# Six fc pieces of the first shared block interleaved with the last block's attention, their weights split in place over the attention weights

## The diff under test

`closing` now holds six of the eleven fc pieces of the first shared block, as twelve groups of 12 matmuls, between the steps of the last block's attention. Their raw weights are loaded over W, Wk and A once these are no longer read, the high parts are written over Wq, Wv and B, and the low part replaces the raw weights in place. Pieces 0 and 1 are split in the last window, the others in `closing`; the first block's input is split in the last two windows, where the next block's input would be. ScalarE applies Silu to the fc groups between the softmax exponentials, and the six hidden tiles are kept, split, in buffers of the attention stage. The transposes of the probabilities go back to the score banks in `closing`, since the two projection banks now take the fc groups. In the shared stage the first block begins with two `proj`, then takes turns of `proj` and the five `fc` that are left, whose raw pieces are loaded behind the barrier; the two groups of routing steps follow pieces 7 and 8 in place of 4 and 6. The routed stage's loads of expert weights wait for the last stores of the shared stage. The same matmuls are made as before.

```diff
...
+EARLY_FC = 6
...
+        base = nc.sbuf_base
+        weight("Wq")
+        weight("Wv")
+        B_hi, B_lo = sb("B_hi", [P, D], F32R), sb("B_lo", [P, D], F32R)
+        weight("Wo")
+        K_odd = sb("KT1", [P, KD, BLK])[:]
+        x1 = [sb(f"x1_{i}", [P, D]) for i in range(2)]
+        xf = sb("xf", [P, 2, HALF])
+        assert nc.sbuf_base == base + 4 * KS * PIECE
+        weight("W")
+        weight("Wk")
         A_hi, A_lo = sb("A_hi", [P, KD, P], F32R), sb("A_lo", [P, KD, P], F32R)
-        B_hi, B_lo = sb("B_hi", [P, D], F32R), sb("B_lo", [P, D], F32R)
+        V = sb("V", [P, UNITS, 2, H // 2, 2 * DH])
+        Q_odd = sb("QT1", [P, KD, BLK])[:]
+        PT = [sb(f"PT{i}", [P, KD, P]) for i in range(2)]
+        xfT = sb("xfT", [P, KD, P])
+        assert nc.sbuf_base == base + 8 * KS * PIECE
+        keep["w_hi"] = nc.alloc_sbuf_tensor_at("s2_w_hi", [P, KS * PIECE], F32R, offset=base)
+        keep["w_lo"] = nc.alloc_sbuf_tensor_at("s2_w_lo", [P, KS * PIECE], F32R, offset=base + 4 * KS * PIECE)
+        keep["w_raw"] = nc.alloc_sbuf_tensor_at("s2_w_raw", [P, KS * PIECE], F32, offset=base + 4 * KS * PIECE)
+        p_hi, p_lo, p_raw = [keep[n][:].rearrange("p (k w) -> p k w", k=KS) for n in ("w_hi", "w_lo", "w_raw")]
...
-        def own_bank(jj, q, u):
-            return is_final(jj, q) and u > 0
-
-        def pt_bank(jj, q, u, half):
-
-
-            return DB[half][:] if own_bank(jj, q, u) else SB[:, 2 * half, :]
+        def is_shared(ii, p):
+            return isinstance(ii, int) and 2 * ii + p == NBLK
...
-                window((last, 1), (last, 0), None, u, (last, 0, u - 1))
+                window((last, 1), (last, 0), (last + 1, 0), u, (last, 0, u - 1))
...
-                def preload():
-
-                    sp.wait_ge(s_sc, NT - UNITS)
-                    sp.wait_ge(s_rope, 8 * NBLK)
-                    sp.wait_ge(s_xlo, KD * NBLK)
-                    sp.wait_ge(s_xfTst, 16 * UNITS)
-                    for u in range(UNITS):
-                        sp.dma_start(keep["rows"][u][:], a["xfT"][u]).then_inc(keep["s_xraw"][u], 16)
-                    for m in range(2):
-                        sp.dma_start(keep["big"][:, m * PIECE:(m + 1) * PIECE], a["shared_w"][m]).then_inc(keep["s_praw"][m], 16)
+                def piece(m):
+                    sp.dma_start(p_raw[:, m, :], a["shared_w"][m]).then_inc(s_piece[m], 16)
...
+                    if is_shared(*ahead) and u > 1:
+                        sp.wait_ge(s_dense, blk(*dense, GROUPS, QG))
+                        for m in (2 * u - 4, 2 * u - 3):
+                            piece(m)
...
+                def piece(m, after):
+                    act.wait_ge(s_piece[m], 16)
+                    act.wait_ge(s_dense, after)
+                    act.activation(p_hi[:, m, :], p_raw[:, m, :], ACT.Copy).then_inc(s_phi, 1)
+
+                def gated(m):
+                    act.wait_ge(s_fcg, 2 * m + 1)
+                    positive(act, s_flo, m - 1)
+                    act.activation(hid[m % 2][:], DB[0][:], ACT.Silu).then_inc(s_silu, 1)
+
+                def hidden(m):
+                    act.wait_ge(s_gated, m + 1)
+                    act.activation(keep["store"][m][0], hid[m % 2][:], ACT.Copy).then_inc(s_fhi, 1)
...
+                    if is_shared(*ahead) and u == UNITS - 1:
+                        piece(0, blk(*dense, GROUPS, VG))
+                        piece(1, blk(*dense, GROUPS, VG))
...
                 def closing(jj, q):
+                    done = blk(jj, q, GROUPS, GROUPS)
                     evict(jj, q, GROUPS - 1)
-                    for u in range(UNITS):
-                        if u:
-                            PTc(jj, q, u, 0)
-                            PTc(jj, q, u, 1)
-                            mix(jj, q, u - 1)
-                        if u + 1 < UNITS:
-                            exp(jj, q, u + 1, 0)
-                        mixT(jj, q, u - 1)
-                        oT(jj, q, u)
-                        router(jj, q, u - 1)
-                        if u + 1 < UNITS:
-                            exp(jj, q, u + 1, 1)
-                    mix(jj, q, UNITS - 1)
-                    mixT(jj, q, UNITS - 1)
-                    router(jj, q, UNITS - 1)
+                    mixT(jj, q, -1)
+                    oT(jj, q, 0)
+                    router(jj, q, -1)
+                    gated(0)
+                    exp(jj, q, 1, 0)
+                    exp(jj, q, 1, 1)
+                    hidden(0)
+                    mix(jj, q, 0)
+                    PTc(jj, q, 1, 0)
+                    PTc(jj, q, 1, 1)
+                    gated(1)
+                    piece(2, done)
+
+                    mixT(jj, q, 0)
+                    oT(jj, q, 1)
+                    router(jj, q, 0)
+                    hidden(1)
...
+                    act.sem_inc(keep["s_xhi"], UNITS)
...
+                def fc(g, chunks=range(KD)):
+
+                    m, f = g // 2, g % 2
+                    if chunks[0] == 0:
+                        pe.wait_ge(s_plo, m + 1)
+                        if m == 0:
+                            pe.wait_ge(s_xlo, KD * (NBLK + 1))
+                            pe.wait_ge(s_free[f], NBLK // 2 * GROUPS)
+                        else:
+                            pe.wait_ge((s_silu, s_gated)[f], m)
+                    last = three(DB[f][:], [((p_hi[:, m, (f * KD + c) * P:(f * KD + c + 1) * P],
+                                              p_lo[:, m, (f * KD + c) * P:(f * KD + c + 1) * P]),
+                                             (x_hi[:, c, :], x_lo[:, c, :])) for c in chunks],
+                                 more=chunks[-1] < KD - 1, before=chunks[0] > 0)
+                    if chunks[-1] == KD - 1:
+                        last.then_inc(s_fcg, 1)
+
                 def closing(jj, q):
-                    for u in range(UNITS):
-                        if u:
-                            wo(jj, q, u - 1)
-                            turn_router(jj, q, u - 2)
-                        if u + 1 < UNITS:
-                            scores(jj, q, u + 1)
-                        if u:
-                            PTp(jj, q, u, 0)
-                            PTp(jj, q, u, 1)
-                            mix(jj, q, u - 1)
+                    for u in range(UNITS - 1):
                         mixT(jj, q, u - 1)
                         PV(jj, q, u)
+                        scores(jj, q, u + 1)
                         router(jj, q, u - 1)
+                        fc(3 * u)
+                        wo(jj, q, u)
+                        turn_router(jj, q, u - 1)
+                        fc(3 * u + 1)
+                        mix(jj, q, u)
+                        fc(3 * u + 2, range(0, KD // 2))
+                        PTp(jj, q, u + 1, 0)
+                        PTp(jj, q, u + 1, 1)
+                        fc(3 * u + 2, range(KD // 2, KD))
+                    mixT(jj, q, UNITS - 2)
+                    PV(jj, q, UNITS - 1)
+                    router(jj, q, UNITS - 2)
+                    fc(9)
                     wo(jj, q, UNITS - 1)
                     turn_router(jj, q, UNITS - 2)
+                    fc(10)
                     mix(jj, q, UNITS - 1)
+                    fc(11, range(0, KD // 2))
                     mixT(jj, q, UNITS - 1)
+                    fc(11, range(KD // 2, KD))
                     router(jj, q, UNITS - 1)
                     turn_router(jj, q, UNITS - 1)
+                    pe.sem_inc(keep["s_fc"], EARLY_FC)
...
+                def product(m):
+                    dve.wait_ge(s_silu, m + 1)
+                    dve.wait_ge(s_fcg, 2 * m + 2)
+                    v.tensor_tensor(hid[m % 2][:], hid[m % 2][:], DB[1][:], ALU.mult).then_inc(s_gated, 1)
+
+                def remainder(m):
+                    dve.wait_ge(s_fhi, m + 1)
+                    hi, lo = keep["store"][m]
+                    v.tensor_tensor(lo, hid[m % 2][:], hi.bitcast(F32), ALU.subtract).then_inc(s_flo, 1)
...
+                    oT(jj, q, 0)
+                    soft(jj, q, 1, 0)
+                    soft(jj, q, 1, 1)
+                    wo(jj, q, 0)
+                    turn_router(jj, q, -1)
+                    norm(jj, q, 1, 0)
+                    product(0)
+                    norm(jj, q, 1, 1)
+                    remainder(0)
+                    piece(2)
+
+                    oT(jj, q, 1)
+                    soft(jj, q, 2, 0)
+                    product(1)
+                    soft(jj, q, 2, 1)
+                    remainder(1)
+                    wo(jj, q, 1)
+                    turn_router(jj, q, 0)
+                    norm(jj, q, 2, 0)
+                    norm(jj, q, 2, 1)
+                    piece(3)
...
+        def held(ii, p, m):
+
+            return store[m if is_block(ii, p, 0) and m < EARLY_FC else (KS * p + m) % 2]
...
+                for m in range(EARLY_FC, KS):
+                    piece(m)
...
                 def body(ii, p, nxt):
```

(189 more changed lines are left out.)

93 lines of the change are left out of this document (53 added, 40 removed).

## What the kernel has to compute

```python
x = x + attn(lora(x, adapter_idx))               # 64 sequences of 64 tokens, D = 512, 16 heads, rope, causal
xf = einsum("bct,bcd->bdt", x, w[cond]).reshape(4096, 512)   # one 64x64 mix matrix per sequence
router = xf @ gate_w.T                           # 8 experts, the top 2 of a softmax
y = sum over the top 2 of p_e * proj_e(silu(fc1_e(xf)) * fc2_e(xf))         # 352 hidden columns
shared = (silu(xf @ shared_fc1.T) * (xf @ shared_fc2.T)) @ shared_proj.T    # 1408 hidden columns
out = x + y + sigmoid(xf @ shared_gate_w.T) * shared
```

## The kernel as it stood

| | |
|---|---|
| median of 3 runs | 1912.64 us (1912.2 to 1914.61) |
| the profiled execution's own time | 1912.94 us |
| its span | 1911.1 us |
| TensorE busy | 1846.0 us, 97% of the span |
| VectorE, ScalarE, GpSimd busy | 45%, 31%, 27% of the span |
| mean granted TensorE clock | 0.991 |

### One profiled run, no edit

How to read it: one execution, slowest core, us unless ns; L and a number is a source line. 1 busy time by engine, 2 the same in 40 slices (tenths; PEclk the granted TensorE clock), 3 DMA queues, 4 the chain that set the end, 5 groups by cost and what they waited for, 6 DMA issues and landing times. The chain is left out here.

```text
span 1911.1 us, 35110 instructions
## 1 busy us (share of the span) xinstructions
PE 1846.0 (97%) x12124; PEld 1551.4 (81%) x12125; DVE 855.5 (45%) x1464; ACT 587.8 (31%) x1065; POOL 513.2 (27%) x611
## 2 busy tenths in 40 slices
PE   7899999999999879999999999999999999999997
PEld 6678787777877658888888888888889999999996
DVE  5685867758687746422122221212232333332321
ACT  4333434344343433111111111111223333333322
POOL 3350432405224000055600000000004444454442
PEclk9999999999999989999999999999999999999999
DMA  5022222222221433102020101102045555544443
GB/s 176 24 69 64 84 65 64 63 69 74 63 75 49 139 109 124 67 1 67 1 68 1 66 29 37 66 1 112 1 156 97 123 125 122 123 82 82 77 78 45
DMA packets 75565, 140.40 MB, mean 73 GB/s; under 512 B 16866, under 2 KB 25954, under 8 KB 75330
## 3 DMA queue, kind: packets, MB, share of 16 engines
q1 hardware_dynamic: 57474, 101.52, 16.2%
q0 software_dynamic: 17984, 37.38, 11.1%
HBM read 86.10 MB, written 52.83 MB: 73 GB/s over the span
## 5 line engine op out<-in xcount | busy, mean ns | idle before, releaser
L1148 PE MATMUL pt<-xb_hi,s_w_hi 128*128 128x512 f32 x704 | 274.9, 391 | 7.2 <-DVE s_w_lo L1307 7.2
L1542 PE MATMUL pu<-s_w_hi 128*128 (+1 forms) x781 | 274.3, 351 | 6.1 <-issue 4.6
L1149 PE MATMUL pt<-xb_lo,s_w_hi 128*128 128x512 f32 x704 | 274.5, 390 | 0.0
L1150 PE MATMUL pt<-xb_hi,s_w_lo 128*128 128x512 f32 x704 | 274.4, 390 | 0.0
L1544 PE MATMUL pu<-s_w_hi,s_w_lo 128*128 (+1 forms) x781 | 267.4, 342 | 0.0
L1543 PE MATMUL pu<-s_w_lo,s_w_hi 128*128 (+1 forms) x781 | 266.9, 342 | 0.0
L1329 DVE TENSOR_TENSOR hidden<-hidden,pt 128x512 f32<-128x512 f32 x88 | 60.5, 688 | 443.3 <-ACT hidden L1092 443.2
L1092 ACT ACTIVATE hidden<-pt 128x512 f32<-128x512 f32 x88 | 52.6, 598 | 505.1 <-PE pt L1150 505.1
L1542 PEld LDWEIGHTS pu<-s_w_hi 128*128 128x128 f32 x781 | 147.7, 189 | 18.1 <-issue 7.9
L1148 PEld LDWEIGHTS pt<-xb_hi,s_w_hi 128*128 128x128 f32 x704 | 132.5, 188 | 34.9 <-issue 7.4
L1632 DVE TENSOR_TENSOR s_w_lo<-pu,s_w_hi 128x384 fp32r<-128x384 f32 x71 | 39.5, 557 | 259.6 <-ACT s_w_hi L1522 259.6
(11 more groups left out here) (222 smaller groups left out, 3554.8 us busy)
## 6 DMA issues: line engine op xcount, KB each, us to landing
e_raw<-in_expert_w SPq DMA_DIRECT2D x14, 704.0 KB, 5.7
big<-in_shared_w SPq DMA_DIRECT2D x11, 768.0 KB, 4.2
x<-in_x SPq DMA_DIRECT2D x32, 256.0 KB, 3.7
x_rows<-x SPq DMA_DIRECT2D x32, 256.0 KB, 2.0
xf_rows<-xf SPq DMA_DIRECT2D x64, 128.0 KB, 2.5
xf_T<-xfT SPq DMA_DIRECT2D x32, 256.0 KB, 3.1
rows<-xf_T SPq DMA_DIRECT2D x32, 256.0 KB, 4.1
x1s<-x_rows SPq DMA_DIRECT2D x32, 256.0 KB, 5.1
```

What stands on the lines that cost most here:

```text
L1148: pe.matmul(out, lh, rh, start=first, stop=False)
L1149: pe.matmul(out, lh, rl, start=False, stop=False)
L1150: return pe.matmul(out, ll, rh, start=False, stop=last)
L1542: pe.matmul(out, lh, w_hi[:, w], start=first, stop=False)
```

## Timing with the edit

Slower: a run takes 1.1% more time than it did.

The change made the kernel slower: 1935.11 us in the median of 4 runs (1933.63 to 1937.16) against 1913.34 us, a ratio of 1.0114 (95% interval 1.0097 to 1.0132), where 1902 us was forecast. The profiled execution has a span of 1934.6 us, 23.5 us longer than before.

What follows compares the result with a forecast made beforehand. The prediction took TensorE to bound the kernel, with idle gaps around the last block's attention: about 21 us to be won less 10.5 us remaining gave 10.5 us, so 1902 us, between 1896 and 1908.

Steps and rivals of the forecast that it cites:

- the term of 1 to 2 us for the first shared block: First shared block: six routing steps of 1.22 us follow each other with only five fc pieces to hide them; 1 to 2 us idle.
- The rival, an overfull VectorE: First shared block: VectorE has too much to do, with routing steps between five pieces; at least 14 us of waits; no chance given.
- The gain that was forecast: Around the last block's attention: 144 fc matmuls moved into TensorE's gaps, 10.5 us won.
- the forecast of 3 us: Turn of the stage: 3 us stay idle, as proj can start at once but the last store and the barrier stay.
- The 1.5 us of low clock behind the turn: Behind the turn of the stage: 1.5 us remain lost to low clock.
- The 2 us: End of the last window: 2 us idle, as ScalarE splits two pieces ahead of the probability copies.
- the inside of the attention: Last block's attention: 3 us idle, from four more VectorE splits and about seven ScalarE changes between Exp and Silu.
- the forecast had left 10.5: All estimated remaining idle and low-clock terms together, taken off the 21 us to be won: 10.5 us.
- the 21 us that the forecast saw to be won: Around the last block's attention: 18.3 us of idle TensorE plus 3 us of low clock, about 21 us.
- ScalarE's changes between Exp and Silu: Each attention unit: table changes in series with VectorE's splits would cost TensorE 4 to 5 us in each of four; 1913 us.

## Looking back

### Why the prediction was wrong

The forecast was 1902 us, 10.5 us faster; the kernel took 1935.11 us, 21.8 us slower than the 1913.34 us before.

**The step that failed** was the term of 1 to 2 us for the first shared block. The forecast looked there for work, the routing steps among fewer pieces, and took TensorE as fed as long as VectorE was not overfull. It did not follow the wait in an unchanged line ahead of ScalarE's copy of a hidden tile (the result of one fc piece, which proj reads). The three new waits of TensorE for weight splits measure 24.7 us.

**The main cause** is a loop through three queues. Before it copies hidden tile m, ScalarE waits for proj of m-2, which with two alternate buffers was always ahead of fc(m) in TensorE's order. The change makes proj lag by two more pieces: proj of m-2 now comes behind fc(m+1). The split of piece m+2 stands behind that copy in ScalarE's queue and behind its remainder in VectorE's, and fc(m+2) is what TensorE wants next. So TensorE ends proj of m-2 and then stands still while the copy (0.63 us), the high part (1.47) and the low part (1.76) run one behind the other, twice with the routing steps in VectorE's queue ahead of the low part. The copies waited 59.1 us for TensorE. For the first two of the three gaps the wait guarded nothing: the slots into which tiles 6 and 7 are copied had been read last by proj of 0 and 1, and only tile 8 was to go into a slot still in use, that of tile 6. With each copy waiting only for the proj that last read its slot, and other slots for tiles 8 and 9, the kernel took 1909.7 us; with the copy's wait kept and all pieces split ahead of it, 1909.2 us. Both took away the loss, so neither the number of fc pieces moved nor the load of VectorE was at fault, but a wait and the order behind it.

The Trainium skill, "PSUM — Partial Sum Buffer", section "Engine vs sequencer instructions", says that the queues of ScalarE and VectorE are strict FIFO. The trace agrees: the split of piece 8 began at 744.15 us, right behind a copy that had waited 10.4 us. Its weights were there: in the run in which all pieces are split ahead of the copies, the shared stage began at the same time within 0.1 us, and the last low part was done at 740.1 us:

```profile
733.34 6.76 DVE L1462 TENSOR_TENSOR s_w_lo<-s_w_raw,s_w_hi 128x1536 fp32r<-128x1536 f32 x4
```

**The rival, an overfull VectorE,** falls. VectorE was busy for 33.8 us of the 88 us of that block. With the routing steps run while it waited for the copy, the same work in the same block, the three waits fell from 24.7 to 12.1 us, in nearly equal gaps, and the time to 1924.4 us. The routing doubled the price of the loop; by itself it costs TensorE about 3 us, as the run shows in which the copies wait for no later proj (2.9 us in the two waits for splits behind routing steps). As the price of the routing alone, the forecast's 1 to 2 us was too small, but of the right kind.

**The clock** added to the loss. After each gap TensorE runs at its low level of 1.2 GHz: behind the gap of 11.0 us the granted clock is 0.50 from 768.5 to 771.7 us, and seven matmuls start 0.43 us apart in place of 0.23, which is about 1.5 us. Three gaps make some 4.5 us, so by this estimate the loop cost about 29 us in all. The stretch from the third unit of the last window to the end of the first shared block became 27.7 and 30.1 us shorter in the two runs that opened the loop; 1.7 us of that are low clock at the turn of the stage, which those two runs did not have.

**The gain that was forecast** is there, but smaller. The wait of 7.2 us at the turn of the stage came down to 0.6 us, and 1.3 us behind the last transposes; the forecast of 3 us was too careful. The 1.5 us of low clock behind the turn came (about 1.7 us in the kernel after), but in three of the four later runs the matmuls behind the same waits started at full pace, so that term was in part luck. The 2 us were right for the probability copies at the end of the last window (2.25 us measured). The term that was mis-sized is the inside of the attention: 3 us forecast, 5.8 us of waits measured (0.74, 3.48 and 1.55), and some 1.4 us of low clock behind the longest, where matmuls start 0.43 us apart. The 3.48 us are a weight split that VectorE holds behind the normalisation of the last unit. With the split put ahead of it, on top of the opened loop, the stretch lost 4.4 us, and 1.31 us of waiting for the probabilities took the place of the 3.48.

With each copy waiting only for the proj that last read its slot, the measured terms are 1.9 us at the turn (0.61 and 1.32), 2.25 us in the last window, 5.8 and 1.4 us in the attention, and 3.5 us of waits in the first shared block: about 15 us where the forecast had left 10.5, the lowest value of its own terms, which add up to 10.5 to 11.5. So of the 21 us that the forecast saw to be won some 6 came, an estimate that the stretch bears out, which was 5.3 us shorter than before.

ScalarE's changes between Exp and Silu, named in the forecast as the way to no gain, at 4 to 5 us in each of four units, cost little. (With that price in place of the 3 us, the forecast's own terms give 1915 to 1919 us, and not the 1913 us it names.) Seven loads of 1.28 us lie in the attention. Two of the waits there, 0.74 and 1.55 us, are for ScalarE's copy of the turned mix, which has a load, a Silu and the high part of a piece ahead of it in the queue; so of the waits shown the loads have a share in at most 2.3 us. The Trainium skill, "ScalarE: Activation LUTs", section "What ACT_TABLE_LOAD costs", gives about 1283 ns for the load and 1380 ns for a drain with every change. The trace has the load, but shows no drain where nothing else holds ScalarE up. Its timeline there, in the kernel after:

```profile
651.04 0.60 ACT L373 ACTIVATE rows<-ps 128x512 f32<-128x512 f32 x1 [2.22 <-PE ps L607]
651.65 1.28 ACT L413 ACT_TABLE_LOAD   x1
652.95 1.15 ACT L413 ACTIVATE probs<-probs 128x512 f32<-128x512 f32 x2
```

Silu ends at 651.64 us, the load begins at 651.65 and ends at 652.93, and the exponential begins at 652.95 us.

What stays open: in the two runs that opened the loop the stretch is 5.3 and 7.6 us shorter than before, while the medians are only 2.6 and 3.1 us below it. The stretch comes from one execution, the median from many. In the first of these two runs the profiled execution was the fastest of ten, and its span is 5.9 us below that of the kernel before, about what its stretch gives. In the second the span is 2.1 us below it, and 4.0 of the missing 5.5 us lie ahead of the first residual add, at 96.31 us in place of 92.31. So part of the difference is in the first 92 us, where executions differ among themselves; whether the new layout has a share in it was not tried.

### What to carry to other kernels

When work is moved ahead on one engine, what it leaves behind moves back: list every wait on a counter of that engine ("proj of m-2 is done") and ask whether the awaited instruction still lies ahead of the waiting one's input in the new order. Ask also what each wait guards: here two of the three that closed the loop asked for more than their buffer needed. A wait for a free buffer that was met without fail in the old order can close a loop in the new one, above all where the next input's preparation stands behind the waiter in the same queue. In a profile it looks like this: the bottleneck waits for an engine that is itself idle, and that engine's idle time ends on the bottleneck.

### What was not expected of the hardware

The beginning of the kernel varies from one execution to the next, with the same instructions: in three runs whose kernels differ only in the first shared block, the mean granted clock of the first 80 us was 1.00, 0.96 and 0.91, and the first residual add came at 91.77, 92.64 and 96.31 us. That is more than the 2.6 us by which the median lay below that of the kernel before when the copies waited only for the proj that last read their slots, and a reason to compare a stretch and not only the end. The windows of the first 80 us, of the runs with the copies so freed, with the routing steps run during the copy's wait, and with all pieces split first (length, busy us of TensorE, its weight loads, VectorE, ScalarE and GpSimd, granted clock, DMA share, GB/s):

```profile
0.00:80.00 80.00, 62.74 (x316) 48.12 (x318) 49.54 (x71) 33.95 (x57) 32.61 (x22) 1.00 0.36 116
```

```profile
0.00:80.00 80.00, 64.21 (x311) 49.79 (x312) 49.04 (x70) 33.25 (x56) 32.61 (x22) 0.96 0.37 116
```

```profile
0.00:80.00 80.00, 63.77 (x296) 49.01 (x298) 45.47 (x63) 32.30 (x54) 32.60 (x22) 0.91 0.37 116
```

The clock at the turn of the stage varies too. Behind the same two waits, 1.32 and 0.61 us long, TensorE had a granted clock of 0.61 from 717.1 to 721.5 us in the kernel after, and of 1.00 for the first 4 us of the shared stage in the runs with the copies freed, with the routing steps run during the copy's wait and with all pieces split first.
